# The first group's query weights are prepared one stage earlier, and the last value stores are awaited one stage later

**Trace summary.** One profiled execution on the slowest core, in us unless ns is written; L12 is line 12 of the kernel. 1 busy time (PEld: TensorE's weight loads), 2 busy tenths in 40 slices (PEclk: granted clock), 3 DMA queues, 4 the chain that ended last, 5 costly groups with the idle time before them and its releaser, 6 DMA issues. The chain is left out here.

```text
span 2326.9 us, 34378 instructions
## 1 busy us (share of the span) xinstructions
PE 2259.0 (97%) x11044; PEld 1876.6 (81%) x11044; DVE 1612.8 (69%) x2655; ACT 1136.9 (49%) x1846; POOL 830.5 (36%) x736
## 2 busy tenths in 40 slices
PE   7899999999989999999999999999999999899998
PEld 5688888888768888888888888888886788687886
DVE  5644444444378888888888888888885666784765
ACT  3233323332266666666666666666663344352442
POOL 4543332233222222212212222222214466672565
PEclk9999999999999999999999999999999999898999
DMA  3255555455332211211221221221201111040210
GB/s 95 74 177 195 189 174 185 166 187 185 132 102 75 81 54 68 81 64 58 81 72 50 81 72 50 81 81 46 76 24 41 50 68 44 33 130 36 73 59 37
DMA packets 106326, 210.99 MB, mean 91 GB/s; under 512 B 9744, under 2 KB 42512, under 8 KB 102928
## 3 DMA queue, kind: packets, MB, share of 16 engines
q1 hardware_dynamic: 106256, 210.10, 26.8%
HBM read 140.86 MB, written 69.21 MB: 90 GB/s over the span
## 5 line engine op out<-in xcount | busy, mean ns | idle before, releaser
L1069 ACT ACTIVATE at_pT_hi<-ps 128x512 fp32r<-128x512 f32 x512 | 278.4, 596 | 351.9 <-PE ps L1173 351.8
L1111 DVE TENSOR_REDUCE at_small<-ps 128x1 f32<-128x1024 f32 x256 | 312.7, 1221 | 88.6 <-PE ps L360 87.8
L1121 DVE TENSOR_TENSOR at_pT_lo<-ps,at_pT_hi 128x512 fp32r<-128x512 f32 x512 | 327.3, 681 | 2.2 <-ACT at_pT_hi L1069 2.2
L1076 ACT ACTIVATE at_probs<-ps,at_small,cols 128x1024 f32<-128x1024 f32 x256 | 309.3, 1208 | 28.9 <-DVE at_small L1113 23.0
L826 POOL TENSOR_TENSOR qkv_acc<-qkv_acc,qkv_sq 128x512 f32<-128x512 f32 x128 | 166.4, 1300 | 322.3 <-ACT qkv_sq L715 318.9
L1173 PEld LDWEIGHTS ps<-ident,at_probs 128*128 128x128 f32 x2048 | 238.4, 140 | 37.9 <-issue 4.2
L1173 PE MATMUL ps<-ident,at_probs 128*128 128x128 f32 x2048 | 265.7, 272 | 2.6 <-DVE at_pT_lo L1121 2.6
L360 PE MATMUL ps<-ln_xT_hi,qkv_w_hi 128*128 128x512 f32 x496 | 194.2, 391 | 9.1 <-DVE qkv_res L787 9.1
L1006 POOL TENSOR_TENSOR at_o_lo<-at_o_raw,at_o_hi 128x512 fp32r<-128x512 f32 x32 | 41.3, 1292 | 439.4 <-ACT at_o_hi L1090 439.4
L1135 DVE SCALAR_TENSOR_TENSOR x<-ps,at_small,x 128x512 f32<-128x512 f32 x256 | 192.1, 751 | 8.0 <-PE ps L360 3.1
L360 PE MATMUL ps<-ln_xT_hi,ln_xT_lo 128*128 128x512 f32 x768 | 196.0, 390 | 0.0
(11 more groups left out here) (263 smaller groups left out, 5267.8 us busy)
## 6 DMA issues: line engine op xcount, KB each, us to landing
scratch_q_hi<-qkv_q_hi SPq DMA_DIRECT2D x64, 256.0 KB, 2.0
scratch_q_lo<-qkv_q_lo SPq DMA_DIRECT2D x64, 256.0 KB, 2.3
scratch_k<-qkv_res SPq DMA_DIRECT2D x64, 256.0 KB, 2.6
scratch_v<-qkv_res SPq DMA_DIRECT2D x64, 256.0 KB, 2.3
k_raw<-scratch_k SPq DMA_DIRECT2D x32, 512.0 KB, 3.5
at_v_raw<-scratch_v SPq DMA_DIRECT2D x32, 512.0 KB, 3.3
qkv_w<-in_Wq SPq DMA_DIRECT2D x8, 1024.0 KB, 6.3
qkv_w<-in_Wk SPq DMA_DIRECT2D x8, 1024.0 KB, 5.0
```

The lines of the kernel that those rows point to most:

```text
L1069: nc.scalar.activation(pT2[jp][0][:, 4 * b:4 * b + 4, w * P:(w + 1) * P], T_BANKS[:, b * HALF:(b + 1) * HALF].rearrange("p (k n) -> p k n" ...
L1076: nc.scalar.activation(probs[l % 4][:], scores(l)[:], ACT.Exp, bias=nbias[:, l % 4:l % 4 + 1], scale=rq[:, l % NT:l % NT + 1], accum_out=s ...
L1111: nc.vector.reduce_max(maxes[:, l % 4:l % 4 + 1], scores(l)[:], AX.X).then_inc(s_max, 1)
L1121: nc.vector.tensor_tensor(pT2[jp][1][out], T_BANKS[:, b * HALF:(b + 1) * HALF].rearrange("p (k n) -> p k n", k=4), pT2[jp][0][out], ALU.su ...
```

**Starting point.**

| what | value |
|---|---|
| median of three runs | 2328.54 us (2326.64 to 2328.67) |
| the profiled execution | 2328.73 us, span 2326.9 us |
| busy share of the span | PE 97%, DVE 69%, ACT 49%, POOL 36% |
| first loads of the projections, issued at | Wq 100.71, bo 101.09, bq 101.56, bk 102.03, gq 102.73, gk 103.20, Wk 103.68, Wv 104.15 us |
| matmuls of the projections start apart | 0.23 us before TensorE's wait at 106 us, 0.43 us right after it |
| evictions of the fifth and the eighth unit start | 121.03 and 129.31 us |
| one unit in the later steady state | 2.72 us |

**Computes.**

```python
x = x + 0.5 * ffn0(layernorm(x))            # 512 -> 2 x 512, silu gate, -> 512
x = x + attention(layernorm(x))
# attention: 32 heads of 128
q = rms_norm(h @ Wq + bq, gq)               # h: 1024 x 512, Wq: 512 x 4096
k = rms_norm(h @ Wk + bk, gk)
v = h @ Wv + bv
out = softmax(q @ k.T / sqrt(128)) @ v      # per head
return out @ Wo + bo
x = x + 0.5 * ffn0(layernorm(x))            # then three parts of the second layer
```

**Patch.** The feed-forward in front of the projections loads the whole query weights of the first group and splits them during its units, into tensors that the projections then use. The smaller copy of two heads goes away. In the projections the four small vectors are loaded first, then the key weights, then the output bias. The stores of the last four value units count on a semaphore of their own, which the attention awaits after it has issued the loads of its first head.

```diff
@@ Core.__init__
+        self.tail_stored = ctx.enter_context(nc.semaphore("tail_stored"))
@@
+class ProjectionPrefetch:
+    early = True
...
+    def load(self, sp):
+        sp.dma_start(self.weights.raw[:], self.src).then_inc(self.s_in, 16)
+
+    def high(self, act):
+        act.wait_ge(self.s_in, 16)
+        self.nc.scalar.activation(self.weights.hi[:], self.weights.raw[:], ACT.Copy).then_inc(self.s_hi, 1)
+
+    def low(self, eng, engine):
+        eng.wait_ge(self.s_hi, 1)
+        engine.tensor_tensor(self.weights.lo[:], self.weights.raw[:], self.weights.hi[:], ALU.subtract)\
+            .then_inc(self.s_lo, 1)
@@ ffn0_block
-            sp.wait_ge(up_done, NH * (MB0 - 1) - 1)
-            sp.wait_ge(w_lo_done, MB0 - 1)
+            if not prefetch.early:
+                sp.wait_ge(up_done, NH * (MB0 - 1) - 1)
+                sp.wait_ge(w_lo_done, MB0 - 1)
             prefetch.load(sp)
@@ vector
-                if u == len(units) - 1:
+                if u == (len(units) - 2 if prefetch.early else len(units) - 1):
                     prefetch.low(v, nc.vector)
@@ scalar
-                if u == len(units) - 1:
+                if u == (len(units) - 3 if prefetch.early else len(units) - 1):
                     prefetch.high(act)
@@ qkv_block, sync
-            load(0, Q)
-            sp.dma_start(bo[:], ins["bo"].partition_broadcast(P)).then_inc(bo_in, 16)
             for n in core.cols:
                 sp.dma_start(core.cols[n], ins[n]).then_inc(core.cols_in, 16)
             load(0, K)
+            sp.dma_start(bo[:], ins["bo"].partition_broadcast(P)).then_inc(bo_in, 16)
@@
-                                .then_inc(stored[u % 4], 16)
+                                .then_inc(core.tail_stored if is_last(g) and u >= 4 else stored[u % 4], 16)
@@
-                sp.wait_ge(stored[i], NGROUPS * 4 * 16)
+                sp.wait_ge(stored[i], (NGROUPS * 4 - 1) * 16)
@@ scalar
-            split(0, Q, 0)
@@ vector
-            split(0, Q)
             v.wait_ge(core.cols_in, 16 * len(core.cols))
@@ tensor
-                        if start and u == FIRST * NH:
-                            pe.wait_ge(w_lo_done, 1)
@@ attention_block, sync
             head(0, 0)
+            sp.wait_ge(core.tail_stored, 4 * 16)
             head(1, 1)
```

More of the change, by code:

```diff
@@ L137 @@
 class Prefetch:
+    early = False
     def __init__(self, core, ctx, tag, following):
@@ L162, in low, with __init__, parts @@
                                      self.first.hi[:, :self.n], ALU.subtract).then_inc(self.s_lo, 1)
+class ProjectionWeights:
+    def __init__(self, core, ctx):
+        self.nc = core.nc
+        self.raw = ctx.enter_context(self.nc.sbuf_tensor("wq_raw", [P, KB, HALF], F32))
+        self.hi, self.lo = (ctx.enter_context(self.nc.sbuf_tensor(f"wq_{n}", [P, KB, HALF], F32R))
+                            for n in ("hi", "lo"))
+    def parts(self, k, h):
+        c = slice(h * HD, (h + 1) * HD)
+        return self.hi[:, k, c], self.lo[:, k, c]
+class ProjectionPrefetch:
+    early = True
+    def __init__(self, core, tag, weights, src):
+        self.nc, self.weights, self.src = core.nc, weights, src
+        self.s_in, self.s_hi, self.s_lo = (core.semaphore(f"{tag}_wq_{n}") for n in ("in", "hi", "lo"))
+    def load(self, sp):
[7 more added lines that the diff above has]
+            .then_inc(self.s_lo, 1)
 class LayerNormBuffers:
@@ L330, in ffn0_first, with qkv_first @@
     return first_products(core, [(part, [(part * KB + k) * P for k in range(KB)]) for part in range(2)])
-def qkv_first(core):
-    return first_products(core, [(NH * h, [(k * FIRST + h) * HD for k in range(KB)]) for h in range(FIRST)])
+def qkv_first(core, weights):
+    return [(core.bank(NH * h), [(weights.parts(k, h), (core.ln.hi[:, k, 0:HALF], core.ln.lo[:, k, 0:HALF]))
+                                 for k in range(KB)]) for h in range(FIRST)]
 def ffn1_first(core):
@@ L412, in _, with ffn0_block @@
                 ln.tensor(pe, k)
-def ffn0_block(core, ins, tag, following, ahead):
+def ffn0_block(core, ins, tag, following, ahead, weights=None):
     nc = core.nc
@@ L424, in sem @@
             return core.semaphore(f"{tag}_{name}")
-        prefetch = Prefetch(core, ctx, tag, following)
+        prefetch = ProjectionPrefetch(core, tag, weights, following[0]) if weights else Prefetch(core, ctx, tag, following)
         ln = LayerNorm(core, ctx, tag, (6, 7), prefetch, ahead)
@@ L574, in _, with qkv_block @@
                 ln.tensor(pe, k)
-def qkv_block(core, ins, scratch):
+def qkv_block(core, ins, scratch, first):
     nc = core.nc
@@ L590, in qkv_block @@
         xT = core.ln
-        w = [sb(f"w{t}", [P, KB, HALF]) for t in range(3)]
-        w_hi = [sb(f"w{t}_hi", [P, KB, HALF], F32R) for t in range(3)]
-        w_lo = [sb(f"w{t}_lo", [P, KB, HALF], F32R) for t in range(3)]
+        w = [first.raw] + [sb(f"w{t}", [P, KB, HALF]) for t in (K, V)]
+        w_hi = [first.hi] + [sb(f"w{t}_hi", [P, KB, HALF], F32R) for t in (K, V)]
+        w_lo = [first.lo] + [sb(f"w{t}_lo", [P, KB, HALF], F32R) for t in (K, V)]
         res = [sb(f"res{i}", [P, HALF]) for i in range(4)]
@@ L635, in load @@
             def load(g, t):
-                wait(sp, w_hi_done, (g - 1) * 3 + t + 1)
-                wait(sp, w_lo_done, (g - 1) * 3 + t + 1)
+                wait(sp, w_hi_done, (g - 1) * 3 + t)
+                wait(sp, w_lo_done, (g - 1) * 3 + t)
                 sp.dma_start(w[t][:], weights[t][bass.ds(g, 1)].rearrange("a p k n -> p (a k) n"))\
                     .then_inc(w_in[t], 16)
-            load(0, Q)
-            sp.dma_start(bo[:], ins["bo"].partition_broadcast(P)).then_inc(bo_in, 16)
             for n in core.cols:
@@ L689, in split @@
             def split(n, t, g):
-                act.wait_ge(w_in[t], (g + 1) * 16)
+                act.wait_ge(w_in[t], (g if t == Q else g + 1) * 16)
                 wait(act, proj_done, (n - 2) * UNITS - 1)
                 nc.scalar.activation(w_hi[t][:], w[t][:], ACT.Copy).then_inc(w_hi_done, 1)
-            split(0, Q, 0)
             def body(g):
@@ L725, in split @@
             def split(n, t):
-                v.wait_ge(w_hi_done, n + 1)
+                v.wait_ge(w_hi_done, n)
                 nc.vector.tensor_tensor(w_lo[t][:], w[t][:], w_hi[t][:], ALU.subtract).then_inc(w_lo_done, 1)
@@ L854, in body @@
                     if not start:
-                        pe.wait_ge(w_lo_done, n + 1)
+                        pe.wait_ge(w_lo_done, n)
                     for u in range(UNITS):
-                        if start and u == FIRST * NH:
-                            pe.wait_ge(w_lo_done, 1)
                         if start and u in (0, NH):
@@ L868, in body @@
                             s = slice((u % 2) * HALF, (u % 2 + 1) * HALF)
-                            pairs = [((w_hi[t][:, k, c], w_lo[t][:, k, c]) if not start or u >= FIRST * NH
-                                      else core.first.parts((k * FIRST + u // NH) * HD),
-                                      (xT.hi[:, k, s], xT.lo[:, k, s])) for k in range(KB)]
+                            pairs = [((w_hi[t][:, k, c], w_lo[t][:, k, c]), (xT.hi[:, k, s], xT.lo[:, k, s]))
+                                     for k in range(KB)]
                         product(nc, core.bank(u % 4), pairs).then_inc(proj_done, 2 if start and u == NH - 1 else 1)
@@ L1722, in macaron @@
         core = Core(nc, ctx)
-        wq_first = ins["Wq_first"].rearrange("p k n -> p (k n)")
         setup_block(core, ins, following=(ins["w12"][0], ins["w12"][1]), ahead=ffn0_first)
-        ffn0_block(core, ins, "f0a", following=(wq_first,), ahead=qkv_first)
         with ExitStack() as attention:
             core.open_attention(attention)
-            qkv_block(core, ins, scratch)
+            with ExitStack() as projection:
+                first = ProjectionWeights(core, projection)
+                ffn0_block(core, ins, "f0a", following=(ins["Wq"][0],), ahead=lambda core: qkv_first(core, first),
+                           weights=first)
+                qkv_block(core, ins, scratch, first)
             attention_block(core, ins, scratch, following=(ins["w12"][0], ins["w12"][1]), ahead=ffn0_first)
@@ L1773 @@
         "Wq": chunks(a["L0_attn_Wq"]), "Wk": chunks(a["L0_attn_Wk"]), "Wv": chunks(a["L0_attn_Wv"]),
-        "Wq_first": c(blocks(a["L0_attn_Wq"])[:, :, :CHUNK // KB]),
         "Wo": c(a["L0_attn_Wo"].reshape(HEADS, HD, DM)), "bo": c(a["L0_attn_bo"]),
```

**Outcome.** Run time stayed within half a per cent, down by 0.21%.

The kernel takes 2323.89 us (median of 20 runs, 2320.41 to 2328.77), against 2327.79 us for the kernel before in the same comparison (20 runs). The ratio is 0.9979 (95% interval 0.9972 to 0.9986), which is 4.9 us less (3.3 to 6.5); the two medians alone differ by 3.9. The profiled execution took 2324.25 us, its span is 2322.5 us.

A forecast was written before the change was run, and what follows sets the result against it. The prediction took the core to be bound by TensorE. It counted 0 (give or take 1.5) at the start of the projections and 2.5 us before the attention, for 2326.0 us, range 2323.0 to 2328.8.

The forecast's parts named there:

- the place that was counted at zero: Start of the projections, TensorE's 9.06 us wait: query weights leave the path, early start given back; 0, give or take 1.5.
- the stores: Between projections and attention, 3.69 us pause: without the wait for the last value store TensorE starts 2.1 us earlier; 2.5 counted.
- TensorE's second start: Start of the projections: key weights land at 107.6, split and eviction end at 112.5 instead of 115.5, 3 us early.
- The give-back at the thirteenth unit: Projections: later output bias moves first key eviction from 136.82 to about 138.9; TensorE, there at 136.7, waits until 139.7.
- a chance of the faster clock: Start of the attention: if the shorter pause spares the slow clock, six score matmuls give 1.2 us more.
- The worst case of the forecast: Thirteenth unit: new wait lowers the clock, one more unit at half rate costs 2.5 us, for 2331 us; slower 0.04.

**Why the prediction fell short.**

**The outcome.** The forecast was 2326.0 us, 2.5 us less, most likely within 0.2%; the ratio is 0.9979, 4.9 us less (3.3 to 6.5). The direction held and the time lay in the range, but the gain was about twice the forecast, and too near to 0.2% to say on which side of it. The main cause is the place that was counted at zero, the start of the projections: with the query weights prepared early and the stores awaited as before, the kernel took 0.9982 of the time before (4.2 us less, 2.1 to 6.3); with only the stores awaited later 0.9995 (0.9986 to 1.0004). In the traces before and after, both terms of the sum were off, in opposite directions: the start gave 1.9 us where 0 was counted, the stores 1.1 where 2.5 was. That the two add up to 3.0, near the forecast, is luck.

**TensorE's second start, right.** Near the start of the projections TensorE stood still for 9.06 us, since VectorE splits weights before it evicts the first PSUM bank; the matmul behind that wait is called the second start here. The forecast had it wait for the split of the key weights alone and come 3 us earlier. Counted from the first matmul of the projections, it came at 14.77 us before and at 12.64 after; in four further traces with the early weights at 11.63 to 11.97, which is the forecast. In the trace after, VectorE's split took 3.00 us instead of 2.29.

**The give-back at the thirteenth unit, the step that failed.** Units go round four PSUM banks, and TensorE needs for the thirteenth the bank that the first key eviction frees. That eviction stands behind GpSimd's additions of the output bias. The prediction moved the end of these additions by the whole delay of the output bias, 2.1 us, and with it the first key eviction to about 38.1 us after the first matmul; TensorE was then to lose all of the 3 us. The chain is there, and its price was mis-sized. The additions did start 2.5 us later, but ended only 0.5 later (21.88 against 21.39), and the eviction came at 36.40 instead of 36.06. TensorE's wait at the thirteenth unit was 1.0 to 1.4 us in three traces with the early weights and nothing to speak of in the trace after, not 3. With the additions moved behind the first group's sums of squares the wait is gone and the last group's first value eviction, near the end of the projections, comes 0.9 to 1.2 us earlier: the chain is on the path, with that price. Counted from the second start, that value eviction comes 495.2 to 495.3 us later in the three traces without the wait, 495.5 in the trace after and 496.7 in the three with it, so that 0.2 to 1.5 us were given back and not 3. What is left of the early start at that eviction is 1.9 us in the trace after, and 1.6 to 1.9 in all four with the early weights and the additions in their place.

**Why the additions ended so little later.** Their 15.41 us were taken as a fixed length. An addition takes 1.26 us at the least, but 3.3 when VectorE has just begun to split weights; two of the eight were so before, one after the change, as the query split was gone. With the bias loaded later still, the additions started a further 2.07 us later, none was so long, and they ended 0.22 us later. The Trainium skill (SBUF — State Buffer, "SBUF: two separate sides") says that VectorE and GpSimd share one pair of ports to SBUF, and that a VectorE instruction with two inputs in SBUF holds it against a reading GpSimd instruction as a whole, "not a bandwidth split"; the traces agree, with 3.3 us against 1.26. The splits pay too: VectorE's key split took 2.28 to 2.29 us in the traces where it wasn't held up and 3.00 to 3.36 where an addition had started just before it.

**The stores, right where they stood, and over-counted behind it.** The forecast was 2.1 us for the wait and 0.4 on top, for a chance of the faster clock. The pause before the first score matmul fell by 1.82 us (3.69 to 1.87), and TensorE kept its full clock behind it in the trace after (granted clock 1.00 in 640 to 645 us), where it had run at the lower one (0.55 in 643.0 to 646.4 us; matmuls 0.23 us apart instead of 0.43): the first exponential came 2.86 us earlier, counted from the last group's first value eviction on both sides. But at the eighth exponential, the last of the first head, only 1.08 of that was left. The start of the attention needs the second head's keys, which are third in line in its transfers and stand behind the moved wait for the stores; counted in the same way they were issued only 1.5 us earlier. ScalarE, whose next instruction was their split, waited 2.13 us for them instead of 0.64, and TensorE 2.83 behind it. TensorE then ran at the lower clock after all (0.52 in 652.0 to 655.3 us): eight transposes and six score matmuls there took 3.66 us from the first start to the last, against 2.16 before. With those keys loaded first ScalarE did not wait for them, and the stretch from the first score matmul to the eighth exponential was 24.64 us, against 25.8 to 26.8 in four traces with the keys third. The forecast had no term for the second head's keys.

**The worst case of the forecast.** It was that the new wait at the thirteenth unit lowers the clock, for 2331 us. Behind waits of 0.96 to 1.40 us there the granted clock was 1.00 (2.4 GHz) in the next 3.2 to 3.3 us of three traces, and the kernel with the bias loaded later still took 2324.15 us.

**What stays open.** The two traces show 2.97 us of the change (1.89 and 1.08), and the timing 4.9, with 3.3 to 6.5 as its interval. So between 0.3 and 3.5 us of the gain are not located. One candidate is the start of the projections without the change: with the stores alone awaited later, where that code is as before, the last group's first value eviction came at 511.32 us after the first matmul instead of 509.99, since VectorE's key split was held up (3.36 us instead of 2.28). Measured from that trace the early weights are worth 2.9 to 3.2 us instead of 1.6 to 1.9. Which of the two is the usual case, one trace of each kernel doesn't show. Stretches without any change differ between the traces by as much as is missing, too: the code behind the attention took 550.64 us before and 547.9 to 550.6 in the other traces.

**What to carry over.**

A load that is taken off a start moves that start only as far as the next thing in the same queue; follow the waiting engine's own order (here the key split ahead of the first eviction) before counting. The length of a GpSimd stretch isn't fixed when VectorE works on SBUF beside it: moving it moves which instructions are held up, and its end moves less than its beginning. When a block is made to start earlier, look for what its first instructions need that doesn't start earlier with it, on every engine.

**What the runs showed beside that.**

The low clock after a thin stretch of TensorE (32 matmuls of 128x1 for the sums of squares, 4.67 us in the trace after) varies from trace to trace with the same instructions. Sixteen us of the last value projections, from 512 us after the first matmul, in the views by stretch of the kernel after and of the run with the bias still later:

```profile
613.60:629.60 16.00, 15.15 (x60) 11.92 (x60) 3.62 (x10) 0.21 (x1) 0.00 (x0) 0.79 0.28 88
```

```profile
615.34:631.34 16.00, 15.15 (x74) 11.93 (x74) 5.79 (x13) 0.22 (x1) 0.00 (x0) 1.00 0.32 101
```

The column after the engines is the granted clock: 0.79 and 1.00. The stretch from the first to the last value eviction of the last group took 28.70 and 25.56 us. That difference of 3 us is as large as both parts of the change together in the traces. That is why the eighth exponentials of single traces can't be compared without the stretches between, and why the parts were read stretch by stretch.
